# Attention heads in half of the partitions each, scores and maxima in row tiles of 64, first pair's queries stacked first

## The chip, the cores and the metric

One Trainium2 chip, all 8 cores. Each of the 4 batches goes to two cores, and each core computes 128 of the 256 rows; no core talks to another. The metric is the device time of the slowest core in microseconds.

## The reference

A decoder layer on x (4, 256, 128) with a context of (4, 1601, 128), 16 heads of 8 columns, all in float32:

```python
# self attention: causal, with a forgetting term FF from head 0 and only 50 kept keys a row
att = einsum('bhid,bhjd->bhij', q, k) / sqrt(8);  S = relu(att[:, 0]) without column 0 and diagonal
FF = cumsum of S shifted by a row;  att = att - FF;  keep = rank(FF) < min(50, i + 1), or the diagonal
x = x + softmax(where(keep, att, -inf)) @ v @ w_proj.T + b_proj        # on layernorm(x)
# cross attention on layernorm(x): 1601 keys, no mask
scores = einsum('bhqd,bhkd->bhqk', q, k) / sqrt(8)
x = x + softmax(scores) @ v @ Wo.T + bo
# mixture of experts on layernorm(x): 8 routed (best 2) and 2 shared experts, 64 hidden columns each
x = x + sum_e gate_e * (silu(xf @ w1_e) * (xf @ w3_e)) @ w2_e + the two shared experts
```

## The kernel before

Instructions are written out by hand for each engine (`@block.sync`, `gpsimd`, `tensor`, `scalar`, `vector`), each engine runs its list in order, and semaphores tie them together. The stages are the self attention (to about 37 us of the profile), the queries of the cross attention (to 43), the cross attention (to 89) and the feed-forward block.

**Cross attention.** Keys and queries are split into three bfloat16 parts each, and six products of parts (`TERMS`) stand one below another in the partitions, so that a bfloat16 matmul gives scores of float32 quality. `Kx` holds for each of 8 pairs of heads the stacked keys: 96 rows (`QK_ROWS`: 16 columns of the pair times 6 terms), and 32 rows of -1. The keys' parts are made by ScalarE (`split_keys`, L918) and TensorE (`minus_part`), written by SyncE to `scr_k` in HBM (L416, three transfers) and read back into `Kx` in the stacked order (L421, six transfers of 16 partitions times 8 pairs). GpSimd fills the rows of -1 (L471). `Qx` holds the stacked queries, once for each head of a pair, the other head's rows multiplied with zero (`side`, L979 and L1190). Rows 96 to 127 of `Qx` get the query's maximum in two parts, so that the matmul itself subtracts it.

For each pair p: `max_set(idx)` (L738) multiplies the queries of one head with two quarters of the keys (two matmuls of 401 columns into the two banks of half of `p_mx`), four sets a pair; VectorE's `take_set` (L1196) reduces each to a maximum per query, and L1205 joins them. The maximum over a subset that covers all keys goes to GpSimd (L523, L525), is turned by `max_rows` (L749) and copied into `Qx` by ScalarE (`keep_max`, L999). `scores(n)` (L766) makes step n of `PLAN`: for pair 0 one head and up to four chunks of 128 keys, for the others both heads (256 columns) and two chunks; ScalarE takes the exponential of the bank (L1009) into one of 8 buffers of `probs`. `sums(m)` (L793) multiplies step m's probabilities with the values `Vx` in float32, each matmul in a column tile of 32: the tile is given by parity of the chunk and by head, so that four fill the array. `fold_sums` (L804) adds the tiles; VectorE divides.

The order on TensorE is three lists by hand: `SETS_TO[n]` and `SUMS_TO[n]` say how many sets and sums are issued by step n, `ROWS_BEFORE` where `max_rows` stands. Scores and row maxima take turns in three banks, `p_s0`, `p_s1`, `p_w`. A set waits for the set two before it to be taken (`set_taken`), scores for the exponential three turns back.

**Before it**, VectorE splits the new queries `q2` in three parts (L1179 to L1185) into `q2_terms`, ScalarE copies a part to its other places (L967), TensorE stacks pairs (`stack_queries`, L722), VectorE keeps pair 0 (L1190), ScalarE the others (`keep_queries`, L979). `cross_values` (L612) makes the values in six groups, `keep_warm` issues matmuls whose result nobody reads. **Behind it**, the feed-forward block: L862 router and shared experts' first layer in one matmul, L863 and L866 the routed ones, gates on VectorE (L1259 to L1279), hidden blocks in `BLOCK_ORDER` (0, shared, 2, 1, 3) turned (`turn_hidden`, L876) and multiplied (`second_layer`, L881).

## Time and profile before

| what | us |
|---|---|
| time, median of 3 runs | 102.49 (101.78 to 102.74) |
| the profiled execution: its own time | 103.07 |
| its span on the slowest core, 0 | 101.3 |
| spans of the eight cores | 99.2 to 101.3 |
| TensorE busy | 91.7 |
| VectorE, ScalarE, GpSimd busy | 65.8, 61.1, 27.8 |

The span runs from the first to the last instruction of a core. The page gives busy times by engine, the span in 40 slices (a slice is 2.53 us), the chain of work that ended last, and groups of instructions with their mean duration and the idle time before them. PE is TensorE, PEld its weight loads, DVE VectorE, ACT ScalarE, POOL GpSimd, SP SyncE. A float32 matmul shows as two or more records. Rows of the chain in order of time are start, duration, engine, tile and line; `x8` counts records. A row of the busy times by stretch has the stretch, its length, the busy time (and count) of PE, PEld, DVE, ACT and POOL, then the granted clock of TensorE (1.00 is 2.4 GHz, 0.50 is 1.2 GHz), the share of the DMA queues and GB/s.

### The profile page before, as it was taken

To read this page: it belongs to the slowest core of one execution; us is meant where nothing else is said; L and a number is where in the kernel's file an instruction comes from. 1 tells how busy PE (TensorE), PEld (TensorE's weight loads), DVE (VectorE), ACT (ScalarE), POOL (GpSimd) and SP (SyncE) were. 2 spreads that over 40 slices of the span, in tenths; PEclk is the share of its full clock that TensorE was granted. 3 is DMA by queue.
4 is the path that set the end of the run, shared out by engine and by line. 5 is a ranking of instruction groups with operands and counts; after the bars stand their busy time and mean duration, and the time that the engine had idled before them with its cause. 6 is when DMAs were issued, how large, how long until landed. Compare 5 with 4: busy or idle time off the path is not lost.

```text
span 101.3 us, 2442 instructions; the slowest of 8 cores (99.2 to 101.3 us)
## 1 busy us (share of the span) xinstructions
PE 91.7 (90%) x940; PEld 58.3 (57%) x940; DVE 65.8 (65%) x179; ACT 61.1 (60%) x135; POOL 27.8 (27%) x63
## 2 busy tenths in 40 slices
PE   5979798999999988999999999999999999979390
PEld 1326446546654846445576657666576698745190
DVE  1550599976861776789997998949985600277811
ACT  5016039796773322893665878788889978714730
POOL 2184769994000007772030301100010100002000
PEclk9999999999955599999999999999999999999955
DMA  1989974758999930000000000000000000000000
GB/s 35 235 231 286 296 290 166 173 157 100 177 219 221 185 87 6 0 3 0 0 6 3 0 0 6 0 0 0 6 0 0 6 0 6 0 0 0 6 0 26
DMA packets 2716, 7.44 MB, mean 73 GB/s; under 512 B 400, under 2 KB 912, under 8 KB 2576
## 3 DMA queue, kind: packets, MB, share of 16 engines
q1 hardware_dynamic: 2560, 7.27, 29.3%
q8 instruction: 7, 0.11, 0.5%
q14 instruction: 5, 0.04, 0.2%
q10 hardware_dynamic: 144, 0.01, 0.1%
HBM read 5.99 MB, written 1.30 MB: 72 GB/s over the span
## 4 chain that ended last, share of the span: by engine, by line
PE 66%; DVE 15%; DMA 10%; issue 3%; ACT 2%; SPq 1%; DVEq 0%
PE p_y L793 12%; DMA ctx_sb<-in_ctxT 10%; PE p_mx L738 10%; PE p_s L766 7%; DVE set_max L1196 6%; PE p_mx L652 5%; PE p_mx L653 4%; PE p_w L766 4%; PE p_mx L670 3%; PE p_w L881 2%; PE p_mx L563 2%; PE p_s L601 2%; PE p_mx L542 2%; PE p_mx L585 2%; PE p_y L601 2%
## 5 line engine op out<-in xcount | busy, mean ns | idle before, releaser
L1196 DVE TENSOR_REDUCE set_max<-p_mx 128x1 f32<-128x802 f32 x32 | 30.5, 987 | 4.9 <-PE p_mx L738 4.6
L1009 ACT ACTIVATE probs<-p_s 128x512 f32<-128x512 f32 (+2 forms) x37 | 20.0, 564 | 4.8 <-PE p_s L766 4.5
L738 PE MATMUL p_mx<-Kx,Qx 128*128 128x401 bf16 x64 | 15.8, 336 | 0.6 <-DVE set_max L1196 0.6
L793 PE MATMUL p_y<-probs,Vx 128*32 128x128 f32 (+1 forms) x392 | 14.9, 269 | 0.0
L766 PE MATMUL p_s<-Qx,Kx 128*128 128x256 bf16 (+3 forms) x77 | 12.7, 262 | 0.0
L793 PEld LDWEIGHTS p_y<-probs,Vx 128*32 128x32 f32 (+1 forms) x392 | 10.5, 109 | 3.5 <-ACT probs L1009 1.7
L1009 ACT ACTIVATE probs<-p_w 128x512 f32<-128x512 f32 (+2 forms) x20 | 10.9, 547 | 2.1 <-PE p_w L766 1.4
L523 POOL CAST xmax_cols<-xmax 128x2 bf16<-128x2 f32 (+1 forms) x9 | 1.7, 194 | 30.6 <-DVE xmax L1205 30.6
L766 PEld LDWEIGHTS p_s<-Qx,Kx 128*128 128x128 bf16 (+1 forms) x77 | 6.8, 99 | 3.9 <-issue 0.6
L918 ACT ACTIVATE k_part<-p_mx,col 128x1024 bf16<-128x1024 f32 (+1 forms) x6 | 5.3, 927 | 5.6 <-PE p_mx L563 4.7
L542 PE MATMUL p_mx<-warm 128*128 128x512 bf16 x23 | 7.2, 461 | 1.2 <-DVE warm L1066 1.2
L948 ACT ACTIVATE sprobs<-raw,smin 128x256 f32<-128x256 f32 x16 | 6.9, 500 | 0.9 <-DVE smin L1111 0.9
L738 PEld LDWEIGHTS p_mx<-Kx,Qx 128*128 128x128 bf16 x64 | 5.0, 98 | 4.0 <-issue 1.8
L766 PE MATMUL p_w<-Qx,Kx 128*128 128x256 bf16 (+3 forms) x40 | 7.2, 261 | 0.0
L652 PE MATMUL p_mx<-ident,sprobs 128*128 128x128 f32 x16 | 6.1, 382 | 0.0
L1104 DVE COPY sprobsT<-p_mx 128x384 f32<-128x384 f32 x5 | 2.8, 558 | 4.3 <-PE p_mx L653 4.3
L471 POOL MEMSET Kx<- 32x6408 f32 x1 | 5.4, 5435 | 0.1
L542 PEld LDWEIGHTS p_mx<-warm 128*128 128x128 bf16 x23 | 2.5, 118 | 4.7 <-issue 2.1
L653 PE MATMUL p_mx<-ident,sprobs 64*128 64x64 f32 x16 | 5.0, 313 | 0.0
L481 POOL TENSOR_TENSOR Vx<-vx_raw,rowb 128x256 f32<-128x256 f32 (+2 forms) x6 | 4.5, 775 | 0.5 <-ACT vx_raw L925 0.5
L766 PEld LDWEIGHTS p_w<-Qx,Kx 128*128 128x128 bf16 (+1 forms) x40 | 3.5, 102 | 1.8 <-issue 0.4
L502 POOL TENSOR_TENSOR rstd<-var,minus_half 128x1 f32<-128x1 f32 x1 | 0.6, 569 | 14.3 <-DVE var L1166 14.3
(228 smaller groups left out, 156.0 us busy)
## 6 DMA issues: line engine op xcount, KB each, us to landing
Kx<-scr_k SPq DMA_DIRECT2D x6, 400.2 KB, 10.4
w<-in_w_all SPq DMA_DIRECT2D x1, 1220.0 KB, 13.6
scr_k<-k_part SPq DMA_DIRECT2D x3, 400.2 KB, 5.1
ctx_sb<-in_ctxT SPq DMA_DIRECT2D x1, 800.5 KB, 9.9
mask<-in_masks SPq DMA_DIRECT2D x1, 576.0 KB, 8.1
rowb<-in_row_bias SPq DMA_DIRECT2D x1, 324.0 KB, 10.6
w<-in_w_all SPq DMA_DIRECT2D x1, 320.0 KB, 3.9
xin<-in_x SPq DMA_DIRECT2D x1, 192.0 KB, 2.8
```

The costliest lines, as they stand in the source:

```text
L471: nc.gpsimd.memset(Kx[QK_ROWS:P].bitcast(F32), MINUS_ONES).then_inc(consts_ready, 1)
L481: nc.gpsimd.tensor_tensor(vx[0:rows, c0:c0 + m, :, 0:D], vx_raw[0:rows, c0:c0 + m, :].rearrange("p t (h d) -> p t h d", d=D), rowb[0:rows, ...
L542: pe.matmul(bank, warm[:, 0:P], warm[:], start=True, stop=True)
L652: pe.transpose(o[:, 0:OWN], sprobs[:, h, 0:P], ident[:])
L653: mm = pe.transpose(o[:, OWN:PT_HEAD], sprobs[BLOCK:OWN, h, P:T], ident[BLOCK:OWN, BLOCK:OWN])
L738: mm = pe.matmul(p_mx[:, 2 * (idx % 2) + i, 0:PIECE], Qx[:, p, s, :], Kx[:, p, k0:k0 + PIECE], start=True, stop=True)
L766: mm = pe.matmul(bank_of(scores_turn(n))[0:rows, j * width:(j + 1) * width], Kx[:, p, c * P:c * P + rows], Qx[:, p, heads[0]:heads[-1] + 1 ...
L793: mm = pe.matmul(y_bank[part][tile0:tile0 + VCOLS, y0 + q0:y0 + q0 + width], Vx[0:rows, v0:v0 + VCOLS], probs[0:rows, n % PROBS, col0:col0 ...
L918: nc.scalar.activation(k_part[:, part, k0:k1], p_mx[:].rearrange("p b n -> p (b n)")[:, k0:k1], ACT.Identity, bias=col[:, B_XK:B_XK + 1]). ...
L948: nc.scalar.activation(sprobs[:, h, :], raw[:, h, :], ACT.Exp, bias=smin[:, h:h + 1], scale=-1.0).then_inc(sexp_ready, 1)
L1009: nc.scalar.activation(probs[0:rows, n % PROBS, 0:width], bank_of(scores_turn(n))[0:rows, 0:width], ACT.Exp).then_inc(exp_ready, 1)
L1196: nc.vector.tensor_reduce(set_max[:, p % 2, n // 2, n % 2:n % 2 + 1], p_mx[:, 2 * (idx % 2):2 * (idx % 2) + 2, 0:PIECE], AX.XY, ALU.max).t ...
```

## The change

- The two heads of a pair get 64 partitions each (`SIDE`): 2 rows for the maximum, 48 for the terms. `Qx` has one copy without a mask, `side` goes. Sets and scores use the 50 rows of one head.
- From pair 1 on a set is both heads over one quarter of the keys instead of one head over two; the maximum is taken per head, four numbers are joined.
- A step of the plan is one head and up to four chunks for every pair: 64 steps instead of 57. Sums go by unit: both heads' steps of the same chunks, 32 units.
- `max_rows` turns both heads' columns in one matmul of `q2_head`, in which the maxima and the terms of a head lie in 64 columns.
- The rows of -1 come by two small transfers from `minus_ones` instead of a fill of `Kx`; parts are written in halves and stacked by 12 transfers of 8 partitions each.
- Pair 0's 16 columns of the queries are split and stacked before the others; fewer `keep_warm` matmuls there, `cross_values` earlier; other places for the copies and sums of the self attention.
- VectorE keeps the sums of pairs 4 to 6 instead of ScalarE.
- In the feed-forward block the router has a matmul of its own, the shared experts' comes after the routed ones, and their block is last in the order; four `keep_warm` matmuls before the hidden blocks.

```diff
-DVE_KEEPS = {0: 5, 2: 11, 3: 12, 5: 15, 7: 15}
-ACT_KEEPS = {1: 5, 4: 12, 6: 15}
-SUMS_AFTER = (12, 15, 15, 15)
+DVE_KEEPS = {0: 7, 1: 7, 3: 14, 5: 15, 6: 15}
+ACT_KEEPS = {2: 8, 4: 13, 7: 15}
+SUMS_BEHIND = (2, 4, 7, 7)
+SUMS_AFTER = (10, 13, 15, 15)
...
-QK_ROWS = TERMS * PAIR
-MAX_ROWS = P - QK_ROWS
+
+
+
+SIDE = P // 2
+MAX_ROWS = 2
+HEAD_ROWS = MAX_ROWS + TERMS * D
...
-PLAN = [(0, (s,), range(c, min(c + TILES, NC))) for s in range(2) for c in range(0, NC, TILES)]
-PLAN += [(p, (0, 1), range(c, min(c + PARITY, NC))) for p in range(1, NP) for c in range(0, NC, PARITY)]
-
-FIRST_STEP = [[p for p, _, _ in PLAN].index(p) for p in range(NP)] + [len(PLAN)]
+
+
+PARTS = [range(c, min(c + TILES, NC)) for c in range(0, NC, TILES)]
+PLAN = [(0, s, part) for s in range(2) for part in PARTS]
+PLAN += [(p, s, part) for p in range(1, NP) for part in PARTS for s in range(2)]
+
+UNITS = [(p, part, [PLAN.index((p, s, part)) for s in range(2)]) for p in range(NP) for part in PARTS]
+UNIT_OF = [[n in steps for _, _, steps in UNITS].index(True) for n in range(len(PLAN))]
...
-STACKED = [range(0, 1), range(1, 2), range(2, 5), range(5, 8)]
+STACKED = [range(0, 1), range(1, 5), range(5, 8)]
...
-WARM_QUERIES = 8
+WARM_QUERIES = 2
+WARM_HIDDEN = 4
...
-ROWS_BEFORE = (0, 3, 7, 13, 20, 27, 34, 39, 48)
-KEEP_SUMS_AFTER = (35, 52)
-FOLD_AFTER = (49, 54)
-TURN_BEFORE = 54
+ROWS_BEFORE = (0, 2, 7, 14, 22, 30, 38, 46, 53)
+KEEP_SUMS_AFTER = 33
+FOLD_AFTER = (52, 59)
+TURN_BEFORE = 29
...
-BLOCK_ORDER = (0, NB_RT, NB_RT // 2, 1, NB_RT // 2 + 1)
+BLOCK_ORDER = (0, NB_RT // 2, 1, NB_RT // 2 + 1, NB_RT)
...
+            sp.wait_ge(ones_ready, 1)
+            for s in range(2):
+                sp.dma_start(Kx[s * SIDE:s * SIDE + MAX_ROWS],
+                             minus_ones[:].unsqueeze(1).to_broadcast([MAX_ROWS, NP, S + S % 2])).then_inc(k_stacked, 16)
+
+            def write_part(part):
+                for half in range(len(KHALVES)):
+                    k0, k1 = KHALVES[half][0][0], sum(KHALVES[half][-1])
+                    sp.wait_ge(k_split, len(KHALVES) * part + half + 1)
+                    sp.dma_start(scr_k[part, :, k0:k1], k_part[:, part, k0:k1]).then_inc(k_written[part], 16)
+
+            def stack_part(part):
+                sp.wait_ge(k_written[part], 32)
                 for term in range(TERMS):
                     if K_PART[term] == part:
-                        sp.dma_start(Kx[term:term + (PAIR - 1) * TERMS + 1:TERMS, :, 0:S],
-                                     scr_k[part].rearrange("(p r) n -> r p n", r=PAIR)).then_inc(k_stacked, 16)
+                        for s in range(2):
+                            r0 = s * SIDE + MAX_ROWS + term
+                            sp.dma_start(Kx[r0:r0 + (D - 1) * TERMS + 1:TERMS, :, 0:S],
+                                         scr_k[part].rearrange("(p s d) n -> s d p n", s=2, d=D)[s]).then_inc(k_stacked, 16)
+
+            write_part(0)
+            write_part(1)
+            stack_part(0)
+            write_part(2)
+            stack_part(1)
+            stack_part(2)
...
-            nc.gpsimd.memset(Kx[QK_ROWS:P].bitcast(F32), MINUS_ONES).then_inc(consts_ready, 1)
-            nc.gpsimd.memset(Qx[QK_ROWS:P].bitcast(F32), 0.0).then_inc(consts_ready, 1)
-            pool.wait_ge(consts_ready, 5)
-            nc.gpsimd.memset(xmax_cols[:], 0.0).then_inc(consts_ready, 1)
+            nc.gpsimd.memset(q2_head[:].bitcast(F32), 0.0).then_inc(slots_zero, 1)
...
+                for quad in range(QUADS):
+                    if SUMS_BEHIND[quad] == pair:
+                        self_sums(quad)
...
+                if n == 0:
+                    pe.wait_ge(x1_ready, 1)
+                    pe.wait_ge(q2_first, 4)
+                elif n == 1:
+                    pe.wait_ge(q2_last, 1)
+                    pe.wait_ge(q2_spread, 2)
+                else:
+                    pe.wait_ge(vx_kept, len(VGROUPS))
                 for i, p in enumerate(STACKED[n]):
-                    mm = pe.matmul(stack_bank[n][0:QK_ROWS, i * OWN:(i + 1) * OWN],
-                                   q2_terms[:, p].rearrange("p r t -> p (r t)"), ident_bf[:], start=True, stop=True)
+                    mm = pe.matmul(stack_bank[n][:, i * OWN:(i + 1) * OWN],
+                                   q2_head[:, 2 * p:2 * p + 2].rearrange("p s c -> p (s c)"), ident_bf[:],
...
+                    s, piece = (n // 2, 2 * (n % 2) + i) if p == 0 else (i, n)
+                    k0, r0 = PIECE_AT[piece], s * SIDE
+                    mm = pe.matmul(p_mx[:, 2 * (idx % 2) + i, 0:PIECE], Qx[r0:r0 + HEAD_ROWS, p, :],
+                                   Kx[r0:r0 + HEAD_ROWS, p, k0:k0 + PIECE], start=True, stop=True)
...
+                r0, r1 = heads[0] * SIDE, (heads[-1] + 1) * SIDE
+                pe.matmul(bank_of(rows_turn(m))[r0:r1, 0:OWN],
+                          q2_head[:, 2 * p + heads[0]:2 * p + heads[-1] + 1].rearrange("p s c -> p (s c)"), ident_bf[:],
...
-                width = len(heads) * OWN
+                    pe.wait_ge(qx_act, 1)
+                r0 = s * SIDE
                 for j, c in enumerate(chunks):
                     rows = min(P, S - c * P)
-                    mm = pe.matmul(bank_of(scores_turn(n))[0:rows, j * width:(j + 1) * width], Kx[:, p, c * P:c * P + rows],
-                                   Qx[:, p, heads[0]:heads[-1] + 1], start=True, stop=True)
+                    mm = pe.matmul(bank_of(scores_turn(n))[0:rows, j * OWN:(j + 1) * OWN],
+                                   Kx[r0:r0 + HEAD_ROWS, p, c * P:c * P + rows], Qx[r0:r0 + HEAD_ROWS, p, :],
...
+            def sums(u):
+
+                p, chunks, steps = UNITS[u]
+                pe.wait_ge(exp_ready, steps[-1] + 1)
...
+                    for s in range(2):
                         v0 = c * VROW + (2 * p + s) * VH
-                        col0 = (i * len(heads) + at) * OWN + q0
+                        col0 = i * OWN + q0
                         tile0 = VCOLS * (j * 2 + s)
                         mm = pe.matmul(y_bank[part][tile0:tile0 + VCOLS, y0 + q0:y0 + q0 + width], Vx[0:rows, v0:v0 + VCOLS],
-                                       probs[0:rows, n % PROBS, col0:col0 + width], start=(c < PARITY),
+                                       probs[0:rows, steps[s] % PROBS, col0:col0 + width], start=(c < PARITY),
...
-            stack_queries(1)
-            stack_queries(2)
-            cross_values(5)
-            pe.wait_ge(k_stacked, 16 * TERMS)
+            keep_warm(1, p_w[:])
...
-            pe.matmul(p_first[:, 0:FIRST], x2cT[:], w[:, W_R:W_R + FIRST], start=True, stop=True).then_inc(first_made, 1)
+            pe.matmul(p_first[:, 0:E_RT], x2cT[:], w[:, W_R:W_R + E_RT], start=True, stop=True).then_inc(first_made, 1)
             pe.matmul(p_h1[:], x2cT[:], w[:, W_1:W_1 + NB_RT * P], start=True, stop=True).then_inc(h1_made, 1)
             for i in range(2):
                 n = NB_RT * P // 2
                 pe.matmul(p_h3[i][:, 0:n], x2cT[:], w[:, W_3 + i * n:W_3 + (i + 1) * n], start=True, stop=True).then_inc(h3_made, 1)
+            pe.wait_ge(logits_ready, 1)
+            pe.matmul(p_first[:, E_RT:FIRST], x2cT[:], w[:, W_1S:W_1S + 2 * P], start=True, stop=True).then_inc(shared_made, 1)
+            keep_warm(WARM_HIDDEN, p_s0[:])
...
+                first, n = Q_PART.index(part), Q_PART.count(part)
+                nc.scalar.activation(q2_terms[:, 2:H, :, first:first + n],
+                                     q2_part[part][:].rearrange("p (h d) -> p h d", d=D).unsqueeze(3).to_broadcast(
+                                         [P, H - 2, D, n]), ACT.Copy).then_inc(q2_spread, 1)
...
+            at = [Q_PART.index(i) for i in range(3)]
+            q2_0 = q2[:, 0:PAIR].rearrange("p (h d) -> p h d", d=D)
+            dve.wait_ge(slots_zero, 1)
+            nc.vector.tensor_copy(q2_terms[:, 0:2, :, at[0]:at[1]],
+                                  q2_0.unsqueeze(3).to_broadcast([P, 2, D, at[1] - at[0]])).then_inc(q2_first, 1)
+            dve.wait_ge(q2_first, 1)
+            nc.vector.tensor_tensor(q2_0, q2_0, q2_terms[:, 0:2, :, at[0]], ALU.subtract).then_inc(q2_first, 1)
+            dve.wait_ge(q2_first, 2)
+            nc.vector.tensor_copy(q2_terms[:, 0:2, :, at[1]:at[2]],
+                                  q2_0.unsqueeze(3).to_broadcast([P, 2, D, at[2] - at[1]])).then_inc(q2_first, 1)
+            dve.wait_ge(q2_first, 3)
+            nc.vector.tensor_tensor(q2_terms[:, 0:2, :, at[2]], q2_0, q2_terms[:, 0:2, :, at[1]],
+                                    ALU.subtract).then_inc(q2_first, 1)
+
+            others = q2[:, PAIR:C]
+            nc.vector.tensor_copy(q2_part[0][:], others).then_inc(q2_cast, 1)
+            dve.wait_ge(q2_cast, 1)
+            nc.vector.tensor_tensor(others, others, q2_part[0][:], ALU.subtract).then_inc(q2_step, 1)
             dve.wait_ge(q2_step, 1)
-            nc.vector.tensor_copy(part[1], by_pair).then_inc(q2_split, 1)
-            dve.wait_ge(q2_split, 2)
-            nc.vector.tensor_tensor(part[2], by_pair, part[1], ALU.subtract).then_inc(q2_split, 1)
-
-            dve.wait_ge(side_step, 3)
+            nc.vector.tensor_copy(q2_part[1][:], others).then_inc(q2_cast, 1)
+
             dve.wait_ge(qx_made, 1)
-            for s in range(2):
-                nc.vector.tensor_scalar(Qx[0:QK_ROWS, 0, s, :], stack_bank[0][0:QK_ROWS, 0:OWN],
-                                        side[0:QK_ROWS, s:s + 1], None, ALU.mult).then_inc(qx_dve, 1)
+            nc.vector.tensor_copy(Qx[:, 0], stack_bank[0][:, 0:OWN]).then_inc(qx_dve, 1)
...
+                pieces = p_mx[:, 2 * (idx % 2):2 * (idx % 2) + 2, 0:PIECE]
+                if p == 0:
+                    nc.vector.tensor_reduce(set_max[:, 0, n // 2, n % 2:n % 2 + 1], pieces, AX.XY, ALU.max).then_inc(set_taken, 1)
+                else:
+                    nc.vector.tensor_reduce(set_max[:, p % 2, :, n:n + 1], pieces, AX.X, ALU.max).then_inc(set_taken, 1)
...
+            pairs = Y_PARTS[1]
+            dve.wait_ge(summed, len(PARTS) * (pairs[-1] + 1))
+            nc.vector.tensor_copy(yT[:, pairs[0]:pairs[-1] + 1].rearrange("p g n -> p (g n)"),
+                                  y_bank[1][:, 0:len(pairs) * OWN]).then_inc(yT_kept, 1)
...
+            act.wait_ge(shared_made, 1)
+            nc.scalar.activation(h3s[:], p_h3s, ACT.Copy, scale=half_rvar[:]).then_inc(h3s_kept, 1)
+            keep_hidden(0, BLOCK_ORDER[0])
+
+            act.wait_ge(h13s_ready, 1)
+            nc.scalar.activation(th[:, NB_RT, :], p_h1s, ACT.Tanh, scale=half_rstd[:]).then_inc(tanh_ready, 1)
```

## Rows read from the trace of the kernel before

**Rows 1.** The page, busy us (share of the span) and instructions of an engine.

```profile
PE 91.7 (90%) x940; PEld 58.3 (57%) x940; DVE 65.8 (65%) x179; ACT 61.1 (60%) x135; POOL 27.8 (27%) x63
```

**Rows 2.** The page, granted TensorE clock in 40 slices, in tenths.

```profile
PEclk9999999999955599999999999999999999999955
```

**Rows 3.** Busy times by stretch; columns as told above.

```profile
22.00:28.10 6.10, 6.10 (x51) 3.83 (x49) 4.18 (x19) 4.50 (x12) 2.02 (x8) 1.00 0.89 163
28.10:35.20 7.10, 7.10 (x64) 4.44 (x64) 3.73 (x15) 3.10 (x9) 0.00 (x0) 0.52 1.00 210
...
46.80:79.20 32.40, 32.19 (x459) 21.54 (x460) 27.81 (x38) 24.91 (x53) 3.92 (x16) 1.00 0.01 2
79.20:88.60 9.40, 9.40 (x195) 7.49 (x194) 1.67 (x4) 8.02 (x17) 0.40 (x2) 1.00 0.02 3
```

**Rows 4.** Groups by line from 46.8 to 88.6 us: busy, mean ns, idle before.

```profile
L1196 DVE TENSOR_REDUCE set_max<-p_mx 128x1 f32<-128x802 f32 x29 | 27.7, 987 | 4.4 <-PE p_mx L738 4.2
...
L738 PE MATMUL p_mx<-Kx,Qx 128*128 128x401 bf16 x56 | 13.9, 336 | 0.4 <-DVE set_max L1196 0.4
...
L766 PEld LDWEIGHTS p_s<-Qx,Kx 128*128 128x128 bf16 x72 | 6.3, 99 | 3.5 <-issue 0.4 <-ACT probs L1009 0.2
```

**Rows 5.** The chain in order of time: start us, us, what.

```profile
43.29 0.40 PE p_mx L738 x2
...
43.71 1.90 DVE set_max L1196 x2
...
45.64 0.15 DVE xmax L1205
...
47.34 0.22 PE p_s L766 x4
...
50.68 0.56 PE p_y L793 x8
...
78.97 0.34 PE p_mx L738 x2
...
87.86 0.69 PE p_mx L793 x24
```

**Rows 6.** The chain in order of time, between 61 and 63 us.

```profile
61.27 0.34 PE p_mx L738 x2
61.62 0.22 PE p_w L766 x2
61.83 0.69 PE p_y L793 x24
...
62.63 0.45 PE p_mx L738 x2
```

**Rows 7.** Timeline of the queries' split and stack: start us, us, instruction, idle before.

```profile
39.98 0.61 DVE L1179 CAST q_terms<-q 128x128 bf16<-128x128 f32 x1
...
40.63 0.34 DVE L1181 TENSOR_TENSOR q<-q,q_terms 128x128 f32<-128x128 f32 x1
...
42.34 0.23 PE L722 MATMUL p_y<-ident_bf,q_terms 128*96 128x128 bf16 x1 [0.23 <-ACT q_terms L967]
```

**Rows 8.** Timeline of the feed-forward block.

```profile
92.36 0.23 DVE L1259 SCALAR_TENSOR_TENSOR logits<-p_mx,rstd,rowb 128x8 f32<-128x8 f32 x1 [0.42 <-PE p_mx L862]
...
97.11 1.91 PE L881 MATMUL p_w<-w,hT 128*128 128x128 f32 x8
```

**Rows 9.** Timeline of TensorE in the self attention's raw scores.

```profile
19.23 0.48 PE L601 MATMUL p_y<-k_sb,q_group 32*128 32x256 f32 x1
19.24 0.48 PE L601 MATMUL p_w<-k_sb,q_group 32*128 32x256 f32 x1
```

**Rows 10.** Timeline of ScalarE, two exponentials in a row.

```profile
77.45 1.08 ACT L1009 ACTIVATE probs<-p_s 128x512 f32<-128x512 f32 x2
```

**Rows 11.** SyncE's stacking transfers by tile Kx; a stretch of busy times.

```profile
L421 SPq DMA_DIRECT2D Kx<-scr_k x6: 554/623/939, 21.2 to 26.6; - x6
...
37.50:38.00 0.50, 0.50 (x4) 0.31 (x4) 0.43 (x4) 0.05 (x1) 0.00 (x0) 1.00 0.00 0
```

198 lines of the change are left out of this document (69 added, 129 removed), and 16 rows, old and new, of tables (SETS_TO, SUMS_TO).

## The prediction, made before the changed kernel was built

> **What bounds the kernel now.** I read the page first: TensorE is busy for 90% of the span, VectorE and ScalarE for 65% and 60% [rows 1], and the granted clock is full except in two places [rows 2]. Busy time over the whole span mixes stages with different limits, so next came the busy times by stretch [rows 3]. From 46.8 to 88.6 us, the cross attention, TensorE works for 41.6 of 41.8 us; VectorE has 4.4 us idle ahead of its reductions there, 4.2 of it waiting for TensorE's products of queries and keys [rows 4]. So in this stretch the end is set by TensorE, with VectorE's maxima close behind. The chain in order of time says what TensorE spends it on [rows 5, 6]: a set of the maxima (L738, two matmuls of 401 columns one after the other) 0.34 us, a score step (L766) 0.22, a step of sums (L793, 8 records, four column tiles side by side) 0.22 to 0.23, and some 0.11 us each time the kind of work changes: the set at 62.63 right behind other tiles takes 0.45, the one at 61.27 takes 0.34.
>
> Ahead of it, the first set can only start once the queries of pair 0 are split in three, spread and stacked [rows 7]; behind it, the feed-forward block is a chain of small steps that ends in a row of second layers at half clock [rows 2, 8].
>
> **Part 1, two heads side by side (sets).** Today a head's 48 rows lie among the other's 48, masked by `side`, so each matmul of a head takes all 128 rows of the array. After the change head 0 sits in partitions 0 to 49 and head 1 in 64 to 113, and from pair 1 on a set is one matmul of either head over the same quarter of the keys, into two banks. Whether two row tiles run at once is shown by the self attention's raw scores, row tiles of 32 partitions into different banks: p_y starts at 19.23 and p_w at 19.24, and both last 0.48 us [rows 9]. I take that for tiles of 64 too: a set goes from 0.34 to 0.17 us. 28 sets (56 of the 64 matmuls) lie behind 46.8 [rows 4], so TensorE loses 28 x 0.17 = 4.7 us. The bounds are nothing (they run in turn) and 4.7.
>
> **Part 2, scores by head.** 117 matmuls, mostly of 256 columns, become 208 of 128. Columns stay the same. Pair 0 already does it by head: four matmuls of 128 columns take 0.22 us at 47.34, 0.055 each, as much as two of 256 at 61.62 [rows 5, 6]. So I cost it at nothing, although a weight load lasts 99 ns [rows 4]: at full height the loads hide completely behind matmuls half as long. That they still do with 64 rows is the weakest point of the sum; its price is a rival below.
>
> **Part 3, sums for both heads' steps.** In pair 0 a step of one head fills only two of the four column tiles: 8 records cost 0.56 us with the change of kind, so 0.45 without [rows 5], against 0.23 for 8 records when four tiles are filled: 24 records in 0.69 [rows 6]. Six full steps at 0.45 become three units at 0.45: 1.3 us less. Later pairs keep their work. A unit waits for both heads' exponentials, one score step later than before, but the list of sums (17 groups in the loop where there were 19) defers them by more than that anyhow. The row maxima are one matmul instead of up to two (nine times, 0.055 each saved seven times): 0.4 us. TensorE's total in the stretch falls by 4.7 + 1.3 + 0.4 = 6.4 us.
>
> **Part 4, ScalarE and VectorE.** There are 64 exponentials instead of 57, but the 48 of 512 columns remain, at 0.54 us apiece when they follow each other [rows 10]; the rest are narrower. That is 26 us and some 4 for short ones and the row maxima, inside 36: hidden, with 5 us of cover. VectorE's sets keep 802 elements each, 0.95 us one after the other (1.90 for two, [rows 5]); reducing to two numbers instead of one I cost at nothing, since the input is what is streamed (bounds: nothing, and one more fixed cost of 0.15 us, that of the small join at 45.64 in [rows 5], per set, 4.2 us in all). The copy of yT for pairs 4 to 6 goes to VectorE behind its last set, where it idles.
>
> **Part 5, first pair's queries first.** Now the whole 128 columns are split, 0.3 to 0.6 us an operation, and the stack matmul comes at 42.34 [rows 7]. After, four dependent operations on 16 columns stand first. Nearest by size is the logits' operation of 8 columns, 0.23 us [rows 8], so 4 x 0.23 = 0.9 from 39.98: 40.9, stacked by 41.1. But the copy of pair 0's stack stands on VectorE behind two casts and a subtraction of the other 112 columns (0.3 each by the subtraction at 40.63, [rows 7]), so it starts at 41.8, not 41.1, and the first set at about 42.1 where it was 43.29 [rows 5]. I take 1.1 us earlier (bounds: 0.3, if the casts cost 0.6 as now, and 1.8). ScalarE's copies of the stack fall from four masked pairs to two, which only frees it. Fewer warming matmuls stand on TensorE here; they had nothing behind them but the waits they fill.
>
> The stacked keys must be there by then. SyncE issues 12 stacking transfers of half the rows instead of 6, plus two for the minus ones, and the writes in halves. At 0.62 us an issue [rows 11] that is 7.4 us instead of 3.7, beginning about 21 us; the bytes are as before, and the queues fall idle at 37.5 (share 0.00, [rows 11]). The cover is 42.1 - 37.5 = 4.6 us; even with all 3.7 us of extra issuing on top it holds. GpSimd's long fill of Kx goes, off the path.
>
> **Part 6, the feed-forward tail.** The router's 8 columns no longer share a matmul with 256 of the shared experts, so the logits come 0.4 us sooner than 92.36. The shared block goes from second to last in the order. Its chain then ends the kernel, but the four other blocks' second layers are done meanwhile instead of in a row of 1.91 us at half clock at the end [rows 8]; following the order of ScalarE and VectorE step by step at 0.3 us each I get 0.8 us less. Four warming matmuls may keep the clock up, worth 1 us more that I don't count. Sum of the tail: 1.2 (bounds 0 and 2.5).
>
> **The self attention** (22 to 35.2 us) is TensorE without a gap [rows 3]; the change only reorders its copies and sums. Same work, nothing taken. The granted clock was 0.52 from 28.1 to 35.2; the new order puts one more group of sums amid the transposes. I take no effect (bounds: the stretch gone, 3.4 us less; 1 us more).
>
> **The sum.** Two limits for the end of cross attention, 88.55 now [rows 5]. TensorE alone: 88.55 - 1.1 - 6.4 = 81.0. VectorE alone: the last set starts on TensorE at 78.97 [rows 5]; without the 4.2 us of idle it would be there at 78.97 - 1.1 - 4.2 = 73.7, and behind it TensorE has the same kind of work as now, 88.55 - 78.97 = 9.6: end at 83.3. The later one counts, so VectorE's maxima become the limit and 2.3 us of what TensorE saves stays unused. Some waiting between the two remains; I add 0.3: 83.6, which is 4.9 less. With the tail 6.1 (from 4.9 + 1.2). The profiled execution took 103.07 us for a span of 101.3, so 97.0; the median shown is 0.6 below it: 96.4 us. Own range 94.8 to 98.3.
>
> **Rivals.** *Row tiles don't run at once* (0.11). For it: no row here shows tiles of 64. Against: [rows 9]. TensorE then saves 1.7 only and is the limit: 88.55 - 1.1 - 1.7 = 85.75, 2.8 less, with the tail 4.0: 98.5 us.
>
> *The clock falls once more* (0.10). Between 41 and 46 there are fewer warming matmuls and half-height matmuls instead of full ones; at 28.1 it fell although TensorE had no gap. A stretch like that of 28.1 to 35.2 costs half of 7.1, 3.5 us: 99.9. Against: short gaps between 43 and 47 left it at full speed.
>
> *Slower: the score matmuls wait for their weight loads* (0.12). If the load of a 64-row tile cannot hide behind a matmul in the same rows, load and matmul follow in turn: 0.099 [rows 4] + 0.055 instead of 0.055. That is 208 x 0.099 = 20.6 us; TensorE would end the stretch at 81.0 + 20.6 = 101.6 where it is 88.55, so 13.1 later, less the tail's 1.2: 103.07 + 11.9 - 0.6 = 114 us. If only the load sets the pace (0.099 each), it is 208 x 0.044 = 9.2 us and 102.9, so it decides against the change from there: 0.055 + (6.1 + 2.6) / 208 = 0.097 us a matmul. For it: nothing here loads 128 columns of bf16 into 64 rows. Against: the four matmuls at 47.34 [rows 5], where load and matmul share all rows and still go at 0.055.
>
> The Trainium skill ("TensorE: Matmul & The Clock Gate", Part 3) says that a weight load overlaps matmuls in flight only when the row groups differ. By that rule the four matmuls at 47.34 would have taken about 0.6 us; the trace disagrees there with 0.22, and for tiles of 64 no row here shows it.
>
> *The first set is not earlier* (within the forecast): 1.1 us dearer, 97.5.
>
> **How the numbers follow.** Forecast 0.62; the clock of the self attention better than now 0.05 (about 93.5); no concurrency 0.11; clock 0.10; loads 0.12. The range 93.8 to 100.2 leaves out the loads, the 0.05 and the tails of the others. A measurement of this kernel tells about 1% from no change. Faster by over 1% takes all but the loads (two of their twelve in a hundred reach only the pace of the load and stay near no change) and a little for unseen waits: 0.85; within 1% 0.05; slower 0.10.
>
> **What would show it.** Right: pairs of L738's successor start within 0.02 us of each other, the four score matmuls of a step still go at 0.055, VectorE's idle before its sets falls from 4.2 to about 1 us, TensorE shows gaps in the cross attention, the first set begins near 42.1 and the last sums end near 83.6. Wrong: a pitch of 0.1 us in the scores; half clock anywhere between 40 and 85; a wait of the first set for the stacked keys; a reduction of over 1.05 us.

## The result and the profile after

The changed kernel takes 106.81 us (median of 6 runs, 104.19 to 108.95) where the kernel before, run beside it, takes 102.63 (6 runs, 101.78 to 106.25). Their ratio is 1.021, with a 95% interval of 1.013 to 1.029: 2% slower where 6% faster was forecast. In some executions of any of these kernels the cores of one die or both run the whole loop at 0.8 of the clock; the ratios here leave those executions out and the medians don't, so where a kernel has no ratio, its median may be too high. The profiled execution took 105.32 us for a span of 103.5, on core 1.

The page of the changed kernel: the busy times, the granted clock and the share of the DMA engines in 40 slices of 2.6 us.

```profile
PE 92.6 (89%) x1024; PEld 58.8 (57%) x1024; DVE 69.4 (67%) x183; ACT 58.2 (56%) x137; POOL 21.7 (21%) x59
...
PEclk9999999999995579955555555999999999999999
DMA  1999974414745451000000000000000000000000
```

Two things differ from [rows 1, 2]. The clock is at half for eight slices in a row, in the first half of the cross attention, where it was full before. And the DMA engines, nearly all busy for a while before, are about half busy from some 16 us up to some 39. By stretches of the changed kernel, with the columns of [rows 3] (the last three are granted clock, DMA share, GB/s):

```profile
22.00:28.00 6.00, 6.00 (x53) 3.64 (x51) 5.35 (x26) 4.78 (x13) 0.00 (x0) 1.00 0.54 157
28.00:35.00 7.00, 7.00 (x70) 5.15 (x69) 3.36 (x14) 2.97 (x9) 0.00 (x0) 0.69 0.51 171
35.00:40.00 5.00, 4.64 (x25) 3.82 (x24) 3.17 (x14) 2.23 (x7) 1.91 (x4) 0.75 0.46 151
40.00:43.00 3.00, 0.43 (x2) 0.13 (x2) 2.93 (x4) 0.00 (x0) 3.00 (x6) 1.00 0.03 9
43.00:46.80 3.80, 2.29 (x7) 0.75 (x8) 3.21 (x7) 1.14 (x2) 0.53 (x2) 0.67 0.01 2
46.80:60.00 13.20, 13.12 (x114) 7.49 (x112) 9.22 (x13) 6.40 (x15) 1.73 (x7) 0.50 0.01 1
60.00:70.00 10.00, 9.80 (x175) 6.60 (x168) 8.13 (x14) 6.92 (x17) 1.37 (x5) 0.76 0.01 2
```

From 40 to 43 us TensorE works for 0.43 us only, while VectorE and GpSimd are both busy all the time. Behind that gap the clock goes down, and the 13.2 us from 46.8 on are all at half speed, although TensorE is then busy without a break. So the reader has two questions: what fills the gap, and what is the loop worth where the clock holds. The timeline of VectorE in the changed kernel answers the first (start us, us, instruction):

```profile
39.40 0.41 DVE L1195 CAST q_head<-q 128x48 bf16<-128x48 f32 x1
39.84 0.34 DVE L1198 TENSOR_TENSOR q<-q,q_head 128x16 f32<-128x16 f32 x1
40.22 0.20 DVE L1200 CAST q_head<-q 128x32 bf16<-128x32 f32 x1
40.45 0.34 DVE L1203 TENSOR_TENSOR q_head<-q,q_head 128x16 bf16<-128x16 f32 x1
40.67 2.93 DVE L1207 CAST q_part<-q 128x112 bf16<-128x112 f32 x1
43.63 0.28 DVE L1209 TENSOR_TENSOR q<-q,q_part 128x112 f32<-128x112 f32 x1
43.94 0.22 DVE L1211 CAST q_part<-q 128x112 bf16<-128x112 f32 x1
44.08 0.28 DVE L1214 CAST Qx<-p_s 128x128 bf16<-128x128 f32 x1
```

The cast of the other 112 columns (L1207) takes 2.93 us; the same cast at L1211 takes 0.22. The copy of pair 0's stack (L1214) is queued behind it, and for that copy the first set waits. The same place in GpSimd's timeline, in the changed kernel:

```profile
39.75 1.19 POOL L531 TENSOR_SCALAR w_late_c<-w_last_c,col 128x128 f32<-128x128 f32 x2
40.89 0.18 POOL L532 COPY w_late_c<-col 128x2 f32<-128x2 f32 x1
41.03 2.08 POOL L508 TENSOR_TENSOR Vx<-vx_raw,rowb 128x256 f32<-128x256 f32 x3
43.08 0.45 POOL L536 TENSOR_TENSOR x1b<-x,rowb 128x128 f32<-128x128 f32 x1
```

and in the kernel before:

```profile
40.34 1.34 POOL L510 TENSOR_SCALAR w_late_c<-w_last_c,col 128x128 f32<-128x128 f32 x2
...
42.49 2.10 POOL L481 TENSOR_TENSOR Vx<-vx_raw,rowb 128x256 f32<-128x256 f32 x3 [0.54 <-ACT vx_raw L925]
```

The cast ends at 43.60, right behind GpSimd's last addition (43.08 + 0.45 = 43.53). In the kernel before the same three additions stood at 42.49, when VectorE had split the queries, and the first of them had waited for ScalarE's copy of the values (L925). ScalarE's own timeline shows why that copy was late, before:

```profile
40.63 0.64 ACT L967 ACTIVATE q_terms<-q_terms 128x256 bf16<-128x256 bf16 x1 [1.67 <-DVE q_terms L1179]
41.57 0.63 ACT L967 ACTIVATE q_terms<-q_terms 128x128 bf16<-128x128 bf16 x1 [0.30 <-DVE q_terms L1183]
41.85 0.83 ACT L925 ACTIVATE vx_raw<-p_mx 128x256 f32<-128x256 f32 x2
```

It stood in ScalarE's list behind two copies of the queries' parts, and each of these waited for a cast of VectorE's split. The diff puts the copies of the values ahead of them:

```diff
+            keep_values(3)
             act.wait_ge(x1cT_made, 1)
...
-            keep_values(3)
             keep_values(4)
-
-            act.wait_ge(side_step, 3)
+            keep_values(5)
```

In the changed kernel ScalarE copies these values at 38.26 and at 39.39:

```profile
39.39 0.39 ACT L947 ACTIVATE vx_raw<-p_y 128x256 f32<-128x256 f32 x1 [0.75 <-PE p_y L627]
```

Nothing ties GpSimd's additions to the split any more, and they moved ahead by 1.5 us, into it.

The chain of the changed kernel in order of time (start us, us, what):

```profile
44.51 1.50 PE p_mx L758 x4
...
67.78 0.22 PE p_s L786 x4
...
69.46 0.34 PE p_mx L758 x4
...
89.42 0.35 PE p_s L786 x8
...
92.06 0.42 PE p_y L867 x2
```

The first set is at 44.51 (forecast 42.1, before 43.29 [rows 5]) and the sums end at 92.06 (forecast 83.6, before 88.55). At full clock, at 69.46, four set matmuls take 0.34 us, 0.17 a set, and four score matmuls 0.22, both as forecast. Against before: 1.2 us at the front, 2.3 more in the loop (47.55 instead of 45.26), 1.3 less in the tail, 2.2 in all, the difference of the two spans.

### The profile page after: what moved, and what is told of

The parts are those of the page before. It is cut to its first block, busy times and chain, and to the rows that moved or that the text cites. A ratio compares the mean times of both kernels' runs of the same rounds, so it can differ in the third digit from the quotient of the medians.

```text
span 103.5 us, 2622 instructions; the slowest of 8 cores (98.8 to 103.5 us)
## 1 busy us (share of the span) xinstructions
PE 92.6 (89%) x1024; PEld 58.8 (57%) x1024; DVE 69.4 (67%) x183; ACT 58.2 (56%) x137; POOL 21.7 (21%) x59
## 4 chain that ended last, share of the span: by engine, by line
PE 66%; DVE 13%; DMA 10%; ACT 4%; issue 3%; SPq 1%; POOL 1%; POOLq 0%; DVEq 0%; ACTq 0%
PE p_y L815 12%; DMA ctx_sb<-in_ctxT 10%; PE p_mx L758 9%; PE p_s L786 6%; PE p_mx L667 4%; PE p_w L786 4%; DVE set_max L1227 3%; PE p_mx L668 3%; DVE q_part L1207 3%; PE p_mx L627 3%; PE p_w L560 2%; PE p_mx L685 2%; PE p_s L619 2%; PE p_mx L581 2%; PE p_mx L826 2%
## 5 line engine op out<-in xcount | busy, mean ns | idle before, releaser
L1227 DVE TENSOR_REDUCE set_max<-p_mx 128x2 f32<-128x802 f32 x28 | 26.7, 989 | 4.6 <-PE p_mx L758 4.5
L1025 ACT ACTIVATE probs<-p_s 128x512 f32<-128x512 f32 (+1 forms) x45 | 20.9, 499 | 4.2 <-PE p_s L786 4.1
L758 PE MATMUL p_mx<-Kx,Qx 50*128 50x401 bf16 x64 | 15.5, 417 | 3.2 <-DVE Qx L1214 3.1
L786 PE MATMUL p_s<-Qx,Kx 50*128 50x128 bf16 (+1 forms) x138 | 15.1, 240 | 0.1
L1025 ACT ACTIVATE probs<-p_w 128x512 f32<-128x512 f32 (+1 forms) x19 | 10.7, 564 | 1.6 <-PE p_w L786 1.1
L786 PEld LDWEIGHTS p_s<-Qx,Kx 50*128 50x128 bf16 (+1 forms) x138 | 9.5, 105 | 2.7 <-ACT probs L1025 1.0
L758 PEld LDWEIGHTS p_mx<-Kx,Qx 50*128 50x128 bf16 x64 | 4.3, 104 | 7.1 <-issue 5.5
L786 PE MATMUL p_w<-Qx,Kx 50*128 50x128 bf16 (+1 forms) x70 | 8.1, 239 | 0.2
L786 PEld LDWEIGHTS p_w<-Qx,Kx 50*128 50x128 bf16 (+1 forms) x70 | 5.4, 106 | 2.1 <-ACT Qx L1016 1.1
L1225 DVE TENSOR_REDUCE set_max<-p_mx 128x1 f32<-128x802 f32 x4 | 3.9, 990 | 2.4 <-PE p_mx L758 2.4
```

Of the source, the lines that this page charges most:

```text
L758: mm = pe.matmul(p_mx[:, 2 * (idx % 2) + i, 0:PIECE], Qx[r0:r0 + HEAD_ROWS, p, :], Kx[r0:r0 + HEAD_ROWS, p, k0:k0 + PIECE], start=True, st ...
L786: mm = pe.matmul(bank_of(scores_turn(n))[0:rows, j * OWN:(j + 1) * OWN], Kx[r0:r0 + HEAD_ROWS, p, c * P:c * P + rows], Qx[r0:r0 + HEAD_ROW ...
L1025: nc.scalar.activation(probs[0:rows, n % PROBS, 0:width], bank_of(scores_turn(n))[0:rows, 0:width], ACT.Exp).then_inc(exp_ready, 1)
L1225: nc.vector.tensor_reduce(set_max[:, 0, n // 2, n % 2:n % 2 + 1], pieces, AX.XY, ALU.max).then_inc(set_taken, 1)
L1227: nc.vector.tensor_reduce(set_max[:, p % 2, :, n:n + 1], pieces, AX.X, ALU.max).then_inc(set_taken, 1)
```

## The experiments

Theories at the start: **A**, the cast is held by GpSimd's work; **B**, the stacked keys land late, as the transfers of 8 rows keep only half of the DMA engines busy; **C**, the few warming matmuls let the clock fall, and the loop is worth its forecast once it doesn't. All experiments but e9 are edits of the changed kernel.

**e1: the casts into every second element.** A remedy tried on a guess of how the cast gets at memory.

```diff
-        q2_part = [sb(f"q2_part{i}", [P, C - PAIR], BF16) for i in range(2)]
+        q2_wide = [sb(f"q2_part{i}", [P, C - PAIR, 2], BF16) for i in range(2)]
+        q2_part = [t[:, :, 0] for t in q2_wide]
```

> The only edit: the two casts of the other 112 query columns (L1207, L1211) write every second element of a tile instead of adjacent ones. Theory A (the 2.93 us cast is a fast two-port copy that cannot run while GpSimd works, and ends 0.06 us behind GpSimd's last operation): the first cast takes 0.25 to 0.35 us, the copy of pair 0's stack starts some 2.6 us earlier, near 41.5 on the core of the profile of after, and the first set follows it unless the stacked keys are late; time 101.5 to 104. Theory B (the cast is slow for its shape, or waits for the stack): it stays above 2 us. Theory C (the stacking transfers at half their rate are the real limit): the cast gets short but the time stays within 1% of 105.3, with TensorE waiting for a transfer on most cores.

Measured: ratio to the kernel before 1.029 [1.022, 1.036]; the cast 2.95 us. The guess fell. Whether it is GpSimd at all was the next test.

**e4: GpSimd's addition to x1b moved behind the first maximum**, so that GpSimd's run of additions ends 0.45 us sooner.

```diff
-            pool.wait_ge(x1_ready, 1)
-            nc.gpsimd.tensor_tensor(x1b[:, 0], x1[:, 0], rowb[:, R_XO:R_XO + C], ALU.add).then_inc(x1b_ready, 1)
...
+                if m == 0:
+                    pool.wait_ge(x1_ready, 1)
+                    nc.gpsimd.tensor_tensor(x1b[:, 0], x1[:, 0], rowb[:, R_XO:R_XO + C], ALU.add).then_inc(x1b_ready, 1)
```

> The only edit: GpSimd's last operation ahead of the maxima, the 0.45 us addition of the bias to x1, stands behind the first maximum instead. Theory A (the cast waits until GpSimd is done): the cast shrinks from 2.93 by 0.45, to 2.45 to 2.55 us, and ends just behind GpSimd's last Vx addition. Theory B (its length has to do with its shape or with TensorE): it stays at 2.93. The time itself hardly moves, 104 to 106.

Measured: the first cast is 2.52 us, and the second 0.22. The timeline of VectorE in e4:

```profile
42.43 2.52 DVE L1208 CAST q_part<-q 128x112 bf16<-128x112 f32 x1
...
45.30 0.22 DVE L1212 CAST q_part<-q 128x112 bf16<-128x112 f32 x1
```

GpSimd's work was cut by 0.45 and the cast by 0.41: it waits for GpSimd, for the whole run of its additions. The times (110.02 to 111.89 us, three runs) are of executions left out above and say nothing.

**e6: the cast replaced by the maximum of the tile with itself**, the same values by an operation of two sources.

```diff
-            nc.vector.tensor_copy(q2_part[0][:], others).then_inc(q2_cast, 1)
+            nc.vector.tensor_tensor(q2_part[0][:], others, others, ALU.max).then_inc(q2_cast, 1)
```

> The 2.93 us plain cast of the other 112 query columns is replaced by an elementwise maximum of the same tile with itself, which gives the same bf16 values. Theory A (the plain copy with one source is held while GpSimd works, an operation with two sources is not): it takes 0.25 to 0.40 us like the subtraction beside it, the copy of pair 0's stack starts near 41.5 instead of 44.08. The first set then starts at 42 on cores where the keys' stack has landed by then and at the landing (42.9 to 44.2) on others. Time 1 to 2.5 us below the changed kernel. Rival (anything on VectorE of this size is held while GpSimd works at this place): the maximum takes 2.5 to 2.9 us and the time stays at that of the changed kernel.

Measured: 107.64 us (107.0 to 111.39, 4 runs), and in VectorE's timeline:

```profile
40.41 0.26 DVE L1207 TENSOR_TENSOR q_part<-q 128x112 bf16<-128x112 f32 x1
40.70 2.70 DVE L1209 TENSOR_TENSOR q<-q,q_part 128x112 f32<-128x112 f32 x1
```

The operation took the 0.26 us that theory A gave it, and nothing was won: the subtraction behind it took over the wait, 2.70 us, until GpSimd's last addition ended. Neither theory had that. The kind of operation (one source or two) makes no difference; what counts is whether it is over before GpSimd's additions begin. The margin is small: in both kernels the operation starts 0.36 us ahead of them (40.67 and 41.03, here 40.41 and 40.77), the maximum takes 0.26 and is through, and the cast, which takes 0.34 alone (e10, next), is caught.

**e10: GpSimd's last additions behind the split.** One wait on GpSimd puts them where they were before the change.

```diff
+            pool.wait_ge(q2_last, 1)
             for n in range(3, len(VGROUPS)):
                 add_values(n)
```

> The changed kernel with one wait added on GpSimd: its last three additions of the values (0.7 us each) and the addition to x1b start only when VectorE has split the queries. Theory (each of VectorE's operations that reads SBUF only is held while GpSimd works on operations with two tensors in SBUF, from 41.03 to 43.53; the two-source maximum of e6 was free because it started before those additions and the subtraction behind it was held in its place): cast 0.2 to 0.3 us, copy of pair 0's stack 41.5 to 41.9, all of the split over by 42.5; first set 42 where the keys have landed and up to 44.2 where not. 1 to 3 us under the changed kernel. Rival (the hold is not GpSimd's, it comes from something at that time, as ScalarE's copies or the landing keys): the cast or the subtraction behind it still takes 2.5 us or more.

Measured, VectorE in e10 (core 5):

```profile
40.57 0.34 DVE L1208 CAST q_part<-q 128x112 bf16<-128x112 f32 x1
40.95 0.28 DVE L1210 TENSOR_TENSOR q<-q,q_part 128x112 f32<-128x112 f32 x1
41.26 0.22 DVE L1212 CAST q_part<-q 128x112 bf16<-128x112 f32 x1
41.39 0.28 DVE L1215 CAST Qx<-p_s 128x128 bf16<-128x128 f32 x1
```

and the first set on the same core, in TensorE's timeline:

```profile
42.28 0.86 PE L759 MATMUL p_mx<-Kx,Qx 50*128 50x401 bf16 x4 [1.02 <-DMA Kx<-scr_k]
```

The hold is gone: cast 0.34 instead of 2.93, copy at 41.39, near the 41.8 that the prediction had for it. This shows A. On four of the eight cores the first set now waits for the stacked keys (up to 3.5 us on one): the late landing of B had been hidden by the hold. The time was 106.49 (104.14 to 110.0), 0.3 under the changed kernel where 1 to 3 were expected: the granted clock from 46.8 to 60 us is still 0.50 to 0.79 on every core. Of these, cores 1, 2 and 3 stood at 0.50 although TensorE waited for only 0.55 us right before their first set.

**e2: the stack in six transfers of 16 rows** (a head's 48 rows 8 apart by dimension, 6 of every 8 in use, the minus ones filled in by GpSimd). And **e9: the kernel before with its transfers of 16 rows split in two of 8**, to see the spread alone.

```diff
-                        for s in range(2):
-                            r0 = s * SIDE + MAX_ROWS + term
-                            sp.dma_start(Kx[r0:r0 + (D - 1) * TERMS + 1:TERMS, :, 0:S],
-                                         scr_k[part].rearrange("(p s d) n -> s d p n", s=2, d=D)[s]).then_inc(k_stacked, 16)
+                        sp.dma_start(Kx[term:term + (PAIR - 1) * SLOTS + 1:SLOTS, :, 0:S],
+                                     scr_k[part].rearrange("(p r) n -> r p n", r=PAIR)).then_inc(k_stacked, 16)
```

> The stacked rows lie 8 apart instead of 6, with the maximum's two rows in the free places, so both heads of a pair form one regular pattern and each product of parts is one transfer of 16 rows again: 6 transfers instead of 12, and GpSimd fills Kx with -1 beforehand as in the kernel before. A head uses 64 rows instead of 50. The slow cast stays. Theory D (a transfer whose outermost dimension is 8 uses 8 of the 16 DMA engines): the share of the DMA engines from 25 to 37 us goes from 0.5 back to 0.9 or more and the keys have landed by 38.5 on every core; no core's first set waits for a transfer, the slowest core gains up to 1.5 us: time 103.5 to 105. Rival E (small descriptors or the interleaved order of writes make the half share): the share stays near 0.5. If the cast alone decides, the time changes by less than 1%.

> The kernel before with each of its six transfers of stacked keys split into two of 8 partitions, the same bytes and the same 24 elements' layout. Theory (a transfer whose slowest dimension has 8 steps is spread over 8 of the 16 queues): the mean busy share of the DMA engines in the keys' stretch falls from 0.9 or more to near 0.5 and the stack lands 3 to 5 us later, past 41, still ahead of the first set at 43.3 on most cores: time 0 to 1.5 us above the kernel before. Rival (the half share in the changed kernel comes from its partitions being 62 apart or from the two extra copies): share stays at 0.9 and nothing moves but 2 us of issuing.

Measured: e2 1.018 [1.010, 1.026], e9 1.002 [0.998, 1.006]. The DMA row of e2's page, and behind it that of e9's:

```profile
DMA  1989975639999800000000000000000000000000
```

```profile
DMA  1989994444555553000000000000000000000000
```

Splitting the transfers of the kernel before brings the half share (4 and 5) by itself, so it is the 8 rows that do it. It costs that kernel nothing: its keys land by 40 us, ahead of the first set at 41.6 to 43.4. In the changed kernel the twelve issues run to 35.5 us instead of 29.0 in e9, since SyncE issues those of the last part only behind its other stacking transfers; only there the cover is used up. The Trainium skill ("DMA: Bandwidth & Descriptors", "Why a DMA increments its semaphore by 16 and not by 1") has a transfer spread over the largest number of engines up to 16 that divides the slowest dimension of both sides, here 8; e9's 0.4 to 0.5 agrees. In time e2 alone wins nothing that the intervals can tell from the changed kernel, as the hold still sets the first set.

e2 shows something else, in the clock. Its TensorE waits for the first set just as long (core 3):

```profile
42.15 1.24 PE L753 MATMUL p_mx<-Kx,Qx 64*128 64x401 bf16 x4 [3.12 <-DVE Qx L1209]
```

but from 46.8 to 60 us the granted clock is 1.00 on four of its cores (3 to 6) and 0.99, 0.93, 0.52 and 0.50 on the other four, where the changed kernel has 0.50 to 0.74 on all eight. The row of core 3 in e2:

```profile
PEclk9999999999999999975999999999999999999999
```

On six cores of e2 the loop takes 43.1 to 43.6 us from the first set to the last sum, and 46.6 and 46.7 on the other two; in the changed kernel it takes 45.1 to 47.6. e7 below, which has the same stack and a gap of 2.9 us, has 1.00, 0.97 and 0.82 on three cores and 0.56 to 0.64 on five. So how long the clock stays down is not settled by the gap: behind a gap of the same length it differs by 3 us of the loop from core to core, and it was full from 46.8 to 60 us only in kernels with e2's edit. The edit changes the transfers and also the matmuls of the loop, which have 64 rows in e2 and 50 in the changed kernel.

**e3: 15 warming matmuls behind pair 0's stack instead of 1.**

```diff
             stack_queries(0)
-            keep_warm(1, p_w[:])
+            keep_warm(15, p_w[:])
```

> The only edit: 15 warming matmuls instead of 1 behind pair 0's stack, some 3.0 us that fill TensorE's wait for the slow cast. Theory F (the half clock from about 42 to 58 us is TensorE's idling before the first set, and costs most of what the row tiles bring): the clock stays full from 40 to 60 us, the first set starts no earlier than before (about 44.4 on the slowest core), the sets and scores of pair 0 go at 0.17 and 0.055 us, and the time falls by 3 to 5 us, to 100.5 to 102.5. Rival G (the clock falls because half-height matmuls do not keep it up): it falls all the same in the sets that follow, and the time stays within 1% of 105.3.

Measured: 103.83 us (101.99 to 110.75, 6 runs), on the chip where the kernel before took 102.88, with the cast held as before. The granted clock of e3's page:

```profile
PEclk9999999999997559999975589999999999999999
```

and, on the same core:

```profile
46.80:60.00 13.20, 12.27 (x151) 7.66 (x150) 10.58 (x15) 7.95 (x17) 1.75 (x7) 0.74 0.00 1
```

Four slices in the loop are below full, and two of them at half, where eight were at half; the clock from 46.8 to 60 is 0.74 where it was 0.50. With the gap filled the clock is full up to 50 us, which shows that the gap let it fall there; a shorter fall remains at 50 us, and the time, 103.83, is above the 100.5 to 102.5 that were expected.

**e7, e8: 16 rows and the two-source maximum, with 1 and with 8 warming matmuls.** The maximum does nothing (e6), so they are e2 with 1 and with 8.

> The two-source maximum and the stack of keys in six transfers of 16 rows together (the layout of e2). Theory (two independent delays, each of which alone is covered by the other): first set at 41.6 to 42.3 on all cores, TensorE's gap before it under 1.5 us, so the clock falls on fewer cores and for a shorter time; 97 to 101 us, at or below the kernel before. Rival (the loop loses its time by its own low activity, whatever comes ahead): half clock stays in the stretch from 47 to 60 on most cores, time above 103.

> As e7_two_source_16_rows with 8 warming matmuls behind pair 0's stack instead of 1. If what is left of the gap before the first set still lets the clock fall, this one keeps it: 96 to 99 us, 1 to 3 under e7. If the gap is no longer what the clock falls by, it is within 0.5 us of e7 (the 7 extra matmuls, some 0.05 to 0.1 us each by the warming ones at full clock, fill time that TensorE waits in).

Measured: e7 104.19 us (102.45 to 104.3, 6 runs), where 97 to 101 were expected; e8 101.16 (99.96 to 102.97, 7 runs), where 96 to 99 were, 0.986 [0.979, 0.993] of the kernel before. e8 was the first version under it, although its first set, at 42.5 to 44.2, is no earlier.

**e11, e12, e13: all three mended.** e11 is e10 and e2 together, e12 has 8 warming matmuls as well. e13 is e12 with the row tiles taken out of the sets of pairs 1 to 7: both sets of a pair use the rows of its first head, so the second head's own maximum is left out, and the time alone means something.

```diff
-                    k0, r0 = PIECE_AT[piece], s * SIDE
+                    k0, r0 = PIECE_AT[piece], (s if p == 0 else 0) * SIDE
```

> e10_adds_behind_split with the stack of keys in six transfers of 16 rows (e2). Theory: both things that can hold the first set are gone: first set at 41.9 to 42.5 on all cores, TensorE waits about 1 us ahead of it, 98 to 101 us. Rival (the clock still falls on most cores because TensorE has little to do between 41 and 47 whatever holds it): clock below 0.93 on five cores or more, time over 102.

> e11_adds_behind_16_rows with 8 warming matmuls behind pair 0's stack instead of 1: the candidate that should be below both kernels. 96.5 to 99 us, ratio to the kernel before 0.95 to 0.97, and 1.5 to 3 below e8_both_warm_8 (101.16), by the 2.1 us that the first set comes sooner. If the start of the loop no longer decides (VectorE's reductions do), it is 100 or more.

> e12_adds_behind_warm_8 with both matmuls of each set of pairs 1 to 7 on the first head's rows (the same columns and the same count of matmuls; the second head's maximum is then the first head's, so the output is not the reference's where that matters). Nothing runs at once in the sets any more. If row tiles that run together are what shortens the sets (Part 1 of the prediction): a set of pair 1 to 7 takes 0.34 us instead of 0.17 at full clock, TensorE gains 28 x 0.17 = 4.7 us of work, and the time is 2 to 4.7 us above e12. If VectorE's reductions bound the loop: 0 to 1 us above it.

Measured: 106.15, 104.8 and 107.83 us in medians; the kernel before had 112.25 on that chip, where it takes 102 to 103 elsewhere. No times can be read from them. In the profiled executions core 4 of e12 and core 4 of e13 both had a clock of 1.0 for the whole span: 93.2 and 95.4 us. All three were run again elsewhere:

**e14 (e12 again), e15 (e14 with the transfers of 8 rows), e16 (e14 with 4 warming matmuls), e18 (with 1, e11 again), e17 (e16 with e13's edit, so without the second head's own maximum).**

> The kernel of e12_adds_behind_warm_8 once more, on another chip: additions behind the split, keys in six transfers of 16 rows, 8 warming matmuls. Theory (Part 1 to 6 of the prediction hold once the hold by GpSimd, the half spread of the keys' transfers and the gap without warming are gone): 98 to 99.5 us, ratio to the kernel before 0.955 to 0.970; spans of 93 to 96 us by core. Rival (the change gains only by cores that keep the clock by luck, and the slowest of eight stays where before has it): ratio 0.98 or more.

> e14_best_again without the transfers of 16 rows: the additions behind the split and 8 warming matmuls, the keys' stack in twelve transfers of 8 rows as in the changed kernel. If the late landing of the stack is a delay of its own: first set 42.5 to 44.2 on the cores where it lands late, 1 to 2.5 us above e14. If the warming matmuls cover it: within 0.5 us of e14.

> e14_best_again with 4 warming matmuls instead of 8. In e12 on the cores at full clock the first set starts some 0.9 us later than in e11, behind the warming matmuls (0.2 us each); 4 of them give back up to 0.8 us where the clock holds. Theory: 0.3 to 0.8 us below e14 if the clock stays as in e14; if fewer of them let it fall on one core in eight, it is 1 us or more above.

> e16_adds_behind_warm_4 (97.86 us) with both matmuls of each set of pairs 1 to 7 on the first head's rows, the edit of e13: same columns, same count, nothing at once; the second head's maximum is the first head's. Theory (Part 1: 28 sets at 0.17 us less each on TensorE, partly under VectorE's reductions): 1.5 to 4.7 us above e16, ratio to the kernel before 0.96 to 0.995. Rival (VectorE bounds the loop, row tiles bring nothing): within 0.5 us of e16.

> The kernel of e11_adds_behind_16_rows once more, on another chip: e16 with 1 warming matmul instead of 4. If warming is not needed once nothing holds the first set: within 0.5 us of e16, perhaps 0.3 below it. If the wait that is left (1 us or so ahead of the first set) still lets the clock fall on one core in eight: 99 us or more.

```
                                        us (lowest, highest), runs     ratio to before, 95%
e14  additions, 16 rows, 8 warming     98.76 ( 98.32, 106.33)  6      0.959  0.955 to 0.963
e15  additions,  8 rows, 8 warming    101.93 ( 99.78, 103.93)  5      -
e16  additions, 16 rows, 4 warming     97.86 ( 96.84,  98.39)  7      0.948  0.942 to 0.953
e18  additions, 16 rows, 1 warming     99.42 ( 96.57, 101.97)  7      -
e17  e16, sets in one row tile         98.38 ( 97.50,  98.68)  6      0.962  0.955 to 0.969
```

e16 beats both kernels: 5.2% under the kernel before, 7% under the changed one. What each piece is worth in that company: the additions behind the split 2.7% (e8 0.986, e14 0.959), row tiles 1.4% (e17, e16). Not all of the 1.4% is the sets' own time: the granted clock from 46.8 to 60 us is below full on four cores of e17 and on one of e16. Where it is full, the loop takes 42.65 us in e17 (four cores) and 41.6 in e16 (seven cores), 1.1 us for the row tiles. A set, two matmuls, takes on core 6 of e16 and of e17:

```profile
63.37 0.17 PE p_mx L754 x2
```

```profile
66.25 0.34 PE p_mx L754 x2
```

e17 was expected 1.5 to 4.7 us above e16; by the medians it is 0.5 above, on another chip. e18 has the lowest single time of all, 96.57, but a median 1.6 above e16, on another chip too: with one warming matmul the clock falls between 40 and 60 us on four of eight cores of its profiled execution, with four on one. Eight are more than it takes: the first set starts 1.33 us behind the copy's start instead of 0.47, and e14 is 1.1% above e16, with intervals that don't meet. Part of that can be the clock, which falls near 50 us on three of e14's cores.

e15 is 3.2 us above e14 by the medians, 1.5 by the fastest. But only one core of e15 shows a wait for the keys (1.3 us). The difference shows in the clock from 46.8 to 60 us, 0.61 on core 6 of e15:

```profile
46.80:60.00 13.20, 12.52 (x164) 8.32 (x162) 9.85 (x16) 8.31 (x19) 2.07 (x7) 0.61 0.01 1
```

and 0.87 on core 6 of e14:

```profile
46.80:60.00 13.20, 11.95 (x202) 8.15 (x205) 11.59 (x19) 10.52 (x24) 2.21 (x8) 0.87 0.01 2
```

The two differ in the transfers, and also in the rows of the matmuls in the loop, 50 or 64 of a tile. A like division runs through the others. With 50 rows (the changed kernel, e1, e3, e4, e6, e10, e15) every core is below full from 46.8 to 60 us, at 0.87 at the most. With 64 rows the spread is wider, and its upper end is full: seven cores are at 1.00 in e16, six in e8 and e18, five in e14, four in e2 and e17, and one in e7. The transfers themselves are an unlikely cause: on core 2 of e15 the keys have landed by 40 us and no set waits for them, and the clock is still 0.87. That it is the rows is argued and not shown, as the rows and the layout of the stack came in one edit. Why the clock falls near 50 us at all, behind a gap that has been filled, stays open.

The loop of e16, where the clock holds, is best read on its core 6 (span 93.3). The chain in order of time:

```profile
40.38 0.46 PE p_mx L754 x2
...
81.88 0.42 PE p_y L863 x2
...
91.08 0.29 DVE xout L1335
```

and the group of VectorE's reductions on the same core from 46 to 88 us:

```profile
L1223 DVE TENSOR_REDUCE set_max<-p_mx 128x2 f32<-128x802 f32 x27 | 25.5, 986 | 1.4 <-PE p_mx L754 1.4
```

From the first set to the last sum it takes 81.88 - 40.38 = 41.5 us; the forecast has 83.6 - 42.1 = 41.5. In the 13.2 us from 46.8 VectorE is busy for 12.5 to 12.8 on seven of e16's eight cores: it is the limit of that stretch. From 60 to 80 us it is not (core 6; TensorE is the first number of busy time, VectorE the third):

```profile
60.00:80.00 20.00, 19.53 (x427) 14.65 (x424) 14.30 (x21) 18.19 (x42) 1.58 (x8) 1.00 0.01 2
```

There TensorE is busy for 19.53 of 20 us and VectorE for 14.3.

## Why the prediction was wrong, step by step

**Part 5 failed, in three sentences of it.** *"the copy of pair 0's stack stands on VectorE behind two casts and a subtraction of the other 112 columns (0.3 each ...)".* The order was right, and a cast costs 0.34 us when it runs alone (e10). It took 2.93, as it ran beside GpSimd's additions. The step looked at the length of these operations before and not at which work of GpSimd they would lie beside: the diff puts ScalarE's copies of the values ahead of its copies of the queries' parts, and that moves three additions of GpSimd by 1.5 us. On core 1 the first set came 2.4 us later than forecast (44.51 against 42.1): 2.6 from the hold (2.93 - 0.34), 0.5 from the small operations (below, measured less forecast), less 0.6 as the split began sooner than before (39.40 instead of 39.98).

*"The cover is 42.1 - 37.5 = 4.6 us; even with all 3.7 us of extra issuing on top it holds".* "The bytes are as before" was right and not enough: with 8 rows a transfer the engines are half shared (0.54, 0.51 and 0.46 in the stretches above, 0.89 and 1.00 in [rows 3]), and the stack lands as late as 44.17 on core 4. In e10 four cores wait for it.

*"Fewer warming matmuls stand on TensorE here; they had nothing behind them but the waits they fill".* They held the clock. This was the dearest of the three: the stretches at 0.50 and 0.76 are 13.2 x 0.50 + 10 x 0.24 = 9.0 us of lost work, and on core 1 the loop took 47.55 us instead of 41.5, so 6 us of them reached the end, at a gap of 3 us. The rival "the clock falls once more" named the mechanism and the place, "between 41 and 46", at a chance of 0.10 and a price of 3.5 us. Both were too low. The gap was the hold's making in good part, but e18 and e16 speak for the warming counting without it too. Nor was the gap all: with the same gap the loop of e2 takes 43.1 to 43.6 us on six cores and some 46.6 on two. So some 3 of the 6 us hang on how long the clock stays down, and no run shows what decides that; matmuls of 50 rows instead of 64 are one candidate. The rival named "half-height matmuls instead of full ones" as one of its two grounds. The price came from the seven microseconds of the self attention, but the stretch went on for eight slices, some 20 us; and the argument against it ("short gaps between 43 and 47 left it at full speed") held for short gaps, while the hold made a gap of 3.1 us.

**Part 1 (sets)** was right in its step: 0.17 us a set at full clock, two row tiles of 64 at once. Its worth in time was counted too high: by the sum's own two limits it should be 81.0 + 4.7 - 83.6 = 2.1 us, and the loops of e17 and e16 at full clock differ by 42.65 - 41.6 = 1.1. Against the kernel before, whose loop took 45.3, the loop of e17 is 2.7 us shorter, where the sum has 3.8 - 2.1 = 1.7 for all but the row tiles. So the other terms gave 1.0 more than counted, and which of them did is open.

**Part 2 (scores)**, the weakest point, held: 0.055 us a matmul. Each head's load hides, and the rival of 114 us has nothing for it. **Part 4** held: 988 ns for a reduction to two numbers against 987 for one [rows 4]; VectorE's idle time ahead of the sets fell from 4.2 to 1.4 us on e16's core 6, forecast about 1, and it became the limit up to 60 us, though not behind that, where TensorE is the busy one. Part 3 and the 0.3 us for remaining waits are not shown singly. That the loop comes out at 41.5 to the tenth is luck in part: a term too large in Part 1 meets terms too small elsewhere.

**Part 5's four small operations** took 1.4 us (39.40 to 40.79) instead of 0.9: 16 columns cost 0.34, more than the 0.23 of the logits' operation by which they were priced. The first of them lies beside an operation of GpSimd, so part of its 0.41 can be a hold; no run parts the two. **Part 6** came out by luck: from the last sum to the end of the span it is 103.5 - 92.06 = 11.4 us where it was 101.3 - 88.55 = 12.7, so 1.3 less, 1.2 forecast. From the last sum to the logits 0.3 went, where 0.4 was forecast. The 0.8 for the order of the hidden layers did not come: from the logits to the last hidden turn it is 0.3 more. What gave the rest is the last turns and the second layers, 1.3 us less, at a granted clock of 1.00 where it was 0.58. Eight of their matmuls before, and in the changed kernel:

```profile
97.32 1.72 PE p_w L881 x8
```

```profile
100.32 0.91 PE p_w L903 x8
```

The sum named that gain of the clock and did not count it. No run takes out the four warming matmuls that were to bring it, so it is not shown that they did. **The self attention** did not stay quite without effect: the clock from 28 to 35 us was 0.69 instead of 0.52, and 0.75 from 35 to 40; the low stretch came later, for no gain that shows.

So the sum comes near a kernel in which VectorE's split, the keys and the clock are left alone: e16 takes 97.86 us where 96.4 was forecast, inside the range, with Part 1 smaller than counted and Part 6 there by the clock. The changed kernel misses it by all three.

## What to carry to other kernels

When a diff moves work of GpSimd, or moves the work of another engine that it waits for, write down which VectorE operations it will now lie beside. Here it was the order of ScalarE's list that had kept GpSimd's additions behind VectorE's casts. An engine can hold another without any semaphore between them, and the time then shows as a long instruction, not as a wait. Price a warming matmul by what the clock costs behind it (here up to 6 us), not by the gap that it fills. And when one late thing is mended and the time doesn't move, look for the next that it hid: e10, e2 and e3 each alone gave at most 3 us and together 9, by the medians.

## What the hardware showed that was not expected

- **VectorE held by GpSimd.** A cast of 112 columns took 2.93 us beside GpSimd's additions of two tensors, 2.52 with one fewer of them, 0.34 with none. It was let in at no point between the four additions, and a cast into every second element was held as well (2.95). Work of GpSimd with one tensor and a column (L531, 39.75 to 40.89) held nothing: subtractions of two tensors on VectorE took 0.34 beside it. Two reductions that read PSUM took 1.89 us beside the additions (e10, core 2, at 43.43), and 1.89 in the kernel before at 43.71. The Trainium skill ("SBUF — State Buffer", "SBUF: two separate sides") has VectorE and GpSimd share a pair of ports by an exclusive lock, and an operation of VectorE with two tensors in SBUF take part in it against one of GpSimd that reads SBUF; the subtraction of e6 (2.70 us) agrees, and the 0.34 us beside L531, which reads SBUF too, does not.
- **Half the share of the DMA engines for transfers of 8 rows**: share 0.4 to 0.5 in e9, 0.9 and more at the height of e2's.
- **The clock behind a gap**: 3 us of little work at 40 us, and half speed for some 20 us of full work behind it. The clock stayed down under a TensorE that was busy 13.12 of 13.2 us. Behind the same gap, with matmuls of 64 rows instead of 50, it was back by 47 us on core 3 of e2, and at 0.50 until 60 us on core 7.
- **Row tiles of 64 partitions run at once**: two matmuls of 401 columns in 0.17 us, and eight score matmuls of neighbouring steps at 89.42 in 0.35, 0.044 each.
